# A two-stage graph network on one core: the first steps of three graphs in another sequence, with two buffers for a state; first rows by block; the last graph's turns on four banks; calls re-ordered

## Chip, cores, metric

One NeuronCore of a Trainium2 chip. The metric is the time of one execution on the device in microseconds (us), the median of three runs.

## What is computed

Sixteen graphs of 512 nodes with 128 features. Each graph goes through a layer norm with relu, then three steps of a gated graph network (messages through the adjacency matrix, then a GRU cell with the same weights in each step), a residual, a second norm with relu, and one attention layer over the neighbours with a second residual:

```python
h = jnp.maximum(_layernorm(x, axis=-1), 0.0)
for i in range(3):
    m = jnp.einsum('bnd,de->bne', h, weight[i])
    aggr = jnp.einsum('bst,bsd->btd', A, m)
    h = _gru_cell(aggr, h, w_ih, w_hh, b_ih, b_hh)
x = x + h
h = jnp.maximum(_layernorm(x, axis=-1), 0.0)
h = jnp.einsum('bsf,of->bso', h, W)
e = leaky(f_i[:, :, None] + f_j[:, None, :])
att = softmax(jnp.where(adj > 0, e, NEG), axis=2)
x = x + jnp.einsum('bij,bjo->bio', att, h)
```

## The kernel before

Everything of a graph stays on the chip: 512 nodes are four blocks of 128 (`C = 4`), and a state is held turned, as 128 features by 512 nodes (`hT`). Products with float32 operands are made as three products of high and low parts (`three`, line 1509), so each value has a `_hi` and a `_lo` tile: ScalarE or VectorE casts the high part, VectorE or GpSimd subtracts to get the low part.

The work is a pipeline written out by hand. In round i (`ITERATIONS` = 20) graph i does step 0, graph i-1 step 1, graph i-2 step 2, graph i-3 its residual and second norm, and graph i-4 the attention. A call `f(i, k, s)` therefore concerns graph i-s, and (2, 2, 1) is step 1 of graph 1. Each engine has its own list of such calls and runs it in order; semaphores tie the engines together. Rounds 5 to 12 of TensorE (6 to 13 of the others) call `full(i)`; the rounds before and after are lists of single calls.

One step on TensorE is `neighbours` (line 1516: eight 128x512 matmuls with the adjacency into bank X, waiting for `nat_lo`), three `from_state` (line 1532: three matmuls each, into R, Z and HN, from `hT_hi` and `hT_lo`) and three `from_neighbours` (line 1549: three matmuls each, into R, Z, IN, from `agg_hi` and `agg_lo`). A `turn_...` call is four 128x128 transposes: `turn_input` (line 1561) the normed input, `turn_state` (line 1573) a state, `turn_result` the state after three steps, `turn_prob` (line 1631) the attention weights. The gates in between are ScalarE's (`own_candidate`, `reset_gate`, `update_gate`, `candidate`) and VectorE's (`reset`, `before_tanh`, `keep`, `renew`, `new_state`).

Ahead of the first matmul that counts, TensorE runs 24 products of the identity (`busy`, line 1480). Between step 0 of graph 0 and step 1 of graph 0, which follows it directly, it runs 11 more (`idle(1, 1, 11)`, line 1731). Then come step 0 of graph 1, step 2 of graph 0, step 1 of graph 1, step 0 of graph 2. There is one buffer `hT[s]` for each place s of the pipeline, so a step must have read its state before the next graph's state is written there.

Graph 0's first rows get a high part in one cast of 128x512 (`natural_high0(0, 0)`, line 965) and a low part in one subtraction (line 943); `turn_input(0, 0)` writes bank X, and `neighbours(0, 0, 0)`, which writes X too, waits until ScalarE has copied X twice (`hT0_done`, `hi_done`).

At the end, the last graph's attention weights are turned in four calls `turn_prob(19, 3, c)` that share banks R and Z, so the third waits for VectorE's copy of the first. VectorE copies all four (`turned_prob`, line 1096), `attend` (line 1671) makes the products into bank IN, and `output` (line 1109) waits for all four `attend` calls before its first block:

```python
dve.wait_ge(att_mm, (i - (GB - 1)) * C)
...
own = IN if gru_done(i - 1) else G2 if last_step(i - 1) else G1
for c in range(C):
    dve.scalar_tensor_tensor(out=out_sb[i % 2][:, c], in0=own[:, c * D:(c + 1) * D], ...
```

`store` (line 238) writes the last graph in four DMAs, one for each block. The copies of graph 14's turned weights, `turned_prob(18, 2, c)`, are all ScalarE's.

## Time and profile before

| what | value |
|---|---|
| time, median of 3 runs | 447.5 us (447.25 to 450.02) |
| time of the profiled execution | 447.63 us |
| its span, first to last instruction | 445.7 us |
| mean granted TensorE clock | 0.999 |
| TensorE busy | 434.5 us (97%) |
| VectorE busy | 410.0 us (92%) |
| ScalarE busy | 369.0 us (83%) |
| GpSimd busy | 192.1 us (43%) |

The span is what the views below cover. The time of the same execution is 1.9 us more, for what lies before the first and after the last instruction. A matmul's busy time in the views is its whole passage (about 0.39 us for 128x512), while matmuls in a row start 0.23 us apart, so the rows' start times, and not their lengths, tell how fast TensorE moves.

### The profile page before, as it was taken

To read this page: it belongs to the slowest core of one execution; us is meant where nothing else is said; L and a number is where in the kernel's file an instruction comes from. 1 tells how busy PE (TensorE), PEld (TensorE's weight loads), DVE (VectorE), ACT (ScalarE), POOL (GpSimd) and SP (SyncE) were. 2 spreads that over 40 slices of the span, in tenths; PEclk is the share of its full clock that TensorE was granted. 3 is DMA by queue.
4 is the path that set the end of the run, shared out by engine and by line. 5 is a ranking of instruction groups with operands and counts; after the bars stand their busy time and mean duration, and the time that the engine had idled before them with its cause. 6 is when DMAs were issued, how large, how long until landed. Compare 5 with 4: busy or idle time off the path is not lost.

```text
span 445.7 us, 7383 instructions
## 1 busy us (share of the span) xinstructions
PE 434.5 (97%) x2280; PEld 356.7 (80%) x2280; DVE 410.0 (92%) x967; ACT 369.0 (83%) x743; POOL 192.1 (43%) x187
## 2 busy tenths in 40 slices
PE   8999999999999999999999999999999999998976
PEld 7778877778888888888888888888888788877865
DVE  4998798899999999999999999999999999899955
ACT  4467668898889898988889898898989988898782
POOL 1243225361573726547372754646274515424110
PEclk9999999999999999999999999999999999999999
DMA  8320030020303021030303003030301200000001
GB/s 322 121 94 1 1 118 2 11 108 23 122 24 119 0 84 60 25 118 26 118 1 106 38 24 119 24 120 23 114 7 53 90 2 24 0 25 0 26 24 49
DMA packets 7671, 26.37 MB, mean 59 GB/s; under 512 B 848, under 2 KB 1360, under 8 KB 5584
## 3 DMA queue, kind: packets, MB, share of 16 engines
q1 hardware_dynamic: 7632, 25.90, 15.9%
q8 instruction: 19, 0.31, 0.3%
q14 instruction: 20, 0.16, 0.1%
HBM read 21.70 MB, written 4.19 MB: 58 GB/s over the span
## 4 chain that ended last, share of the span: by engine, by line
PE 86%; DVE 6%; ACT 4%; issue 2%; POOL 0%; DVEq 0%; POOLq 0%
PE X L1528 18%; PE G L1648 5%; PE R L1512 5%; PE R L1514 5%; PE Z L1512 5%; PE R L1513 5%; PE Z L1514 4%; PE Z L1513 4%; PE X L1580 3%; PE G L1512 3%; PE G L1514 3%; PE G L1513 3%; PE HN L1512 2%; PE IN L1512 2%; PE IN L1514 2%; PE G L1668 2%
## 5 line engine op out<-in xcount | busy, mean ns | idle before, releaser
L297 POOL TENSOR_TENSOR hT_lo<-hT,hT_hi 128x512 fp32r<-128x512 f32 x43 | 58.1, 1352 | 138.3 <-ACT hT_hi L433 72.5
L1528 PE MATMUL X<-A_ring,nat_hi 128*128 128x512 f32 x192 | 77.7, 405 | 1.7 <-DVE nat_lo L985 1.6
L1528 PE MATMUL X<-A_ring,nat_lo 128*128 128x512 f32 x192 | 75.3, 392 | 0.0
L315 POOL TENSOR_TENSOR y<-h2n,wa 128x1024 f32<-128x1024 f32 x14 | 37.6, 2689 | 25.5 <-ACT h2n L489 25.4
L1528 PEld LDWEIGHTS X<-A_ring,nat_hi 128*128 128x128 f32 x192 | 36.1, 188 | 11.5 <-DVE nat_lo L985 3.6
L445 ACT CAST agg_hi<-X 128x512 fp32r<-128x512 f32 x48 | 28.3, 589 | 17.0 <-PE X L1528 16.8
L1528 PEld LDWEIGHTS X<-A_ring,nat_lo 128*128 128x128 f32 x192 | 36.1, 188 | 7.1
L527 ACT ACTIVATE e_mid<-e_mid,nmax 128x512 f32<-128x512 f32 x56 | 41.0, 742 | 0.0
L453 ACT ACTIVATE HN<-HN,bias 128x512 f32<-128x512 f32 x48 | 31.8, 663 | 6.7 <-PE HN L1514 6.7
L473 ACT ACTIVATE tz<-Z,bias 128x512 f32<-128x512 f32 x48 | 33.5, 699 | 4.5 <-PE Z L1514 3.8
L1092 DVE CUSTOM_DVE_ANT_0 e_mid<-e_mid,neg_ring 128x512 f32<-128x512 f32 x56 | 37.0, 700 | 0.0
L479 ACT ACTIVATE IN<-IN,outer_in 128x512 f32<-128x512 f32 x48 | 32.0, 666 | 5.1 <-DVE IN L1008 4.6
L1106 DVE TENSOR_TENSOR probT_lo<-G,probT_hi 128x512 fp32r<-128x512 f32 x56 | 36.0, 678 | 0.1
L463 ACT ACTIVATE tr<-R,bias 128x512 f32<-128x512 f32 x48 | 33.6, 700 | 1.7 <-PE R L1514 1.7
L1008 DVE TENSOR_TENSOR IN<-rv,IN 128x512 f32<-128x512 f32 x48 | 33.1, 689 | 1.9 <-PE IN L1514 0.9
L520 ACT ACTIVATE e_mid<-G,f 128x512 f32<-128x512 f32 x56 | 34.3, 693 | 0.0
L1024 DVE SCALAR_TENSOR_TENSOR IN<-tz,IN 128x512 f32<-128x512 f32 x48 | 32.8, 683 | 1.4 <-ACT IN L479 1.1
L991 DVE TENSOR_TENSOR agg_lo<-X,agg_hi 128x512 fp32r<-128x512 f32 x48 | 32.7, 682 | 1.4 <-ACT agg_hi L445 0.9
L1000 DVE SCALAR_TENSOR_TENSOR rv<-tr,HN 128x512 f32<-128x512 f32 x48 | 32.3, 673 | 1.9 <-ACT tr L463 1.9
L1034 DVE SCALAR_TENSOR_TENSOR hT<-kept,IN 128x512 f32<-128x512 f32 x48 | 32.5, 678 | 1.1
L288 POOL TENSOR_TENSOR nat_lo<-h,nat_hi 128x512 fp32r<-128x512 f32 x15 | 21.0, 1401 | 27.9 <-DVE nat_hi L965 21.7
L1016 DVE SCALAR_TENSOR_TENSOR kept<-tz,hT 128x512 f32<-128x512 f32 x48 | 32.7, 682 | 0.2 <-ACT tz L473 0.2
(167 smaller groups left out, 1289.9 us busy)
## 6 DMA issues: line engine op xcount, KB each, us to landing
adj_raw<-in_adj SPq DMA_DIRECT2D x16, 1024.0 KB, 5.0
x_ring<-in_x SPq DMA_DIRECT2D x16, 256.0 KB, 2.7
out_x<-out_sb SPq DMA_DIRECT2D x8, 256.0 KB, 2.0
out_x<-inner_in SPq DMA_DIRECT2D x7, 256.0 KB, 2.0
inner_in<-in_inner SPq DMA_DIRECT2D x1, 384.0 KB, 6.5
outer_in<-in_outer SPq DMA_DIRECT2D x1, 325.0 KB, 6.0
out_x<-inner_in SPq DMA_DIRECT2D x4, 64.0 KB, 1.7
```

Source lines behind the costliest of these rows:

```text
L297: pool.tensor_tensor(hT_lo[s][:], hT[s][:], hT_hi[s][:].bitcast(F32), ALU.subtract).then_inc(lo_done[s], 1)
L315: pool.tensor_tensor(y[:], h2n[:].rearrange("p c (o d) -> p c o d", o=1).broadcast_to([P, C, 2, D]), wa[:].rearrange("p (o t) d -> p o t d ...
L463: act.activation(tr[:], R[:], ACT.Tanh, bias=bias[:, 0:1], scale=0.5).then_inc(tr_done, 1)
L473: act.activation(tz[:], Z[:], ACT.Tanh, bias=bias[:, 1:2], scale=0.5).then_inc(tz_done, 1)
L520: act.activation(e(i)[:, c], (HN if gru_done(i - 1) else G0)[:], ACT.Prelu, bias=fi, alpha=SLOPE).then_inc(e_done, 1)
L527: act.activation(e(i)[:, c], e(i)[:, c], ACT.Exp, bias=nmax[:, k % 2, c:c + 1], scale=-1.0, accum_out=psums[:, k % 2, c:c + 1]).then_inc(e ...
L1092: dve.tensor_tensor_reduce(out=e(i)[:, c], in0=e(i)[:, c], in1=neg_ring[:, k, c], scale=-1.0, scalar=3.0e38, op0=ALU.add, op1=ALU.min, acc ...
L1106: dve.tensor_tensor(probT_lo[:, :, c * P:(c + 1) * P], (G1, G2)[c % 2][:].rearrange("p (j q) -> p j q", j=C), probT_hi[:, :, c * P:(c + 1) ...
L1512: pe.matmul(acc[:], w_lo, v_hi, start=start, stop=False)
L1513: pe.matmul(acc[:], w_hi, v_lo, start=False, stop=False)
L1514: return pe.matmul(acc[:], w_hi, v_hi, start=False, stop=stop)
L1528: mm = pe.matmul(X[:], part[s][:, c], A_ring[:, (k - s) % RING, c], start=(c == 0 and part is nat_hi), stop=(c == C - 1 and part is nat_lo))
```

## The change

- The sequence of the first steps is now: step 0 of graph 0, step 0 of graph 1, step 1 of graph 0, step 1 of graph 1, step 2 of graph 0, step 0 of graph 2. `idle(1, 1, 11)` is gone and `busy` has 12 products where it had 24. `steps`, `through` and `before` count semaphores by this sequence.
- `hT[0]` to `hT[2]` have two buffers each (`held(s, j)` picks one by graph number). `hT_hi[s]` stays single, and where a state of the next graph comes right behind, `state_high` waits until TensorE has used the old one.
- Graph 0's first rows: high and low part by block of 128x128 (`first_rows_high`, `first_rows_low`), and `neighbours(0, 0, 0)` waits for each block by itself. `turn_input(0, 0)` writes bank R, so `neighbours(0, 0, 0)` no longer waits for the copies of X.
- Last graph: its four turns go to R, Z, X and G0 with no wait between them; three are copied by VectorE and the last one by ScalarE; `attend` writes IN, IN, HN and G1; `output` waits block by block. Three of the four copies of graph 14's turned weights pass from ScalarE to VectorE.
- Calls are re-ordered in all lists, in `full` too.

```diff
+    def steps(i):
+        return (0, 1) if i == 1 else (1, 2, 0) if i == 2 else (2, 1, 0)
...
-        hT = [sb(f"hT{s}", [P, N]) for s in range(LAYERS + 1)]
+        hT = [[sb(f"hT{s}_{t}", [P, N]) for t in range(2 if s < LAYERS else 1)] for s in range(LAYERS + 1)]
...
             def state_high(i, k, s):
                 if on(i, s - 1):
                     act.wait_ge(h_done, through(i, s - 1))
+                    if on(i, s) and through(i, s) > through(i, s - 1):
+                        for used in (hn_mm, r_mm, z_mm):
+                            act.wait_ge(used, through(i, s))
...
+            def first_rows_high(c):
+                dve.wait_ge(h0_done, c + 1)
+                dve.tensor_copy(nat_hi[0][:, c], h0[:, c]).then_inc(first_hi_done, 1)
+
+            def first_rows_low(c):
+                dve.wait_ge(first_hi_done, c + 1)
+                dve.tensor_tensor(nat_lo[0][:, c], h0[:, c], nat_hi[0][:, c].bitcast(F32),
+                                  ALU.subtract).then_inc(first_lo_done, 1)
...
             def turned_prob(i, k, c):
-                if gru_done(i - 1):
+                if by_product(i - 1):
                     dve.wait_ge(prob_turned, (i - GB) * C + (c + 1))
-                    dve.tensor_copy(probT(i)[:, c], (R, Z)[c % 2][:]).then_inc(last_probT_done, 1)
+                    own, done = ((R, Z, X)[c], last_probT_done) if gru_done(i - 1) else (G1, probT_done)
+                    dve.tensor_copy(probT(i)[:, c], own[:]).then_inc(done, 1)
...
+                    if not gru_done(i - 1):
+                        dve.wait_ge(att_mm, (i - (GB - 1)) * C)
...
                     for c in range(C):
+                        if gru_done(i - 1):
+                            dve.wait_ge(att_mm, (i - GB) * C + max(c + 1, 2))
+                            own = (IN, IN, HN, G1)[c]
...
             def neighbours(i, k, s):
                 if on(i, s):
-                    if s == 0:
-                        pe.wait_ge(nat_lo_done[0], i + 1)
+                    if i == 0:
+                        pe.wait_ge(A_done, 1)
+                    elif s == 0:
+                        pe.wait_ge(nat_lo_done[0], i)
                         pe.wait_ge(A_done, i + 1)
                         pe.wait_ge(hT0_done, i + 1)
                         pe.wait_ge(hi_done[0], i + 1)
...
                     for c in range(C):
+                        if i == 0:
+                            pe.wait_ge(first_lo_done, c + 1)
...
             def full(i):
                 from_state(i, i % RING, 2, HN)
                 from_state(i, i % RING, 2, Z)
+                turn_state(i, i % RING, 1)
                 from_neighbours(i, i % RING, 2, Z)
-                turn_state(i, i % RING, 1)
                 from_neighbours(i, i % RING, 2, R)
+                turn_result(i, i % RING)
+                turn_prob(i, i % RING, 0)
                 from_neighbours(i, i % RING, 2, IN)
-                turn_prob(i, i % RING, 0)
-                turn_result(i, i % RING)
                 neighbours(i, i % RING, 1)
```

TensorE's list in words, by calls, for the start (before on the left, after on the right):

| before | after |
|---|---|
| busy x24, make_wa, turn_input graph 0, make_wi 0 and 1 | busy x12, make_wa, turn_input graph 0, make_wi 0, 1 and 2 |
| step 0 of graph 0 | step 0 of graph 0, with turn_input of graph 1 ahead of its from_neighbours |
| make_wi 2, idle x11, turn_state, make_wa_rows | |
| step 1 of graph 0 | step 0 of graph 1 |
| step 0 of graph 1 | step 1 of graph 0 |
| step 2 of graph 0 | step 1 of graph 1, with make_wa_rows ahead |
| step 1 of graph 1 | step 2 of graph 0 |

TensorE at the end of graph 0's step 0. Before (bank names as in the code; the last three rows open step 1 of graph 0):

```order
L1512 MATMUL Z<-agg_hi,wi_lo 128x512
L1513 MATMUL Z<-agg_lo,wi_hi 128x512
L1514 MATMUL Z<-agg_hi,wi_hi 128x512
L1495 MATMUL G2<-inner_in 128x384
L1490 MATMUL HN<-ident 128x128 x11
L1580 MATMUL X<-ident,hT1 128x128 x4
L1506 MATMUL G0<-outer_in 128x128
L1507 MATMUL G0<-outer_in 128x128
L1512 MATMUL Z<-hT_hi1,whh_lo 128x512
L1513 MATMUL Z<-hT_lo1,whh_hi 128x512
L1514 MATMUL Z<-hT_hi1,whh_hi 128x512
```

The same place of the change (`X<-ident,h0` is `turn_input` of graph 1, and `nat_hi0` are its rows):

```order
L1551 MATMUL HN<-hT_hi0,whh_lo 128x512
L1552 MATMUL HN<-hT_lo0,whh_hi 128x512
L1553 MATMUL HN<-hT_hi0,whh_hi 128x512
L1615 MATMUL X<-ident,h0 128x128 x4
L1551 MATMUL R<-agg_hi,wi_lo 128x512
...
L1553 MATMUL Z<-agg_hi,wi_hi 128x512
L1571 MATMUL X<-A_ring,nat_hi0 128x512
L1571 MATMUL X<-A_ring,nat_lo0 128x512
```

The eleven products of the identity are gone, the turn of graph 1's input stands ahead of the nine matmuls that need `agg_lo`, and step 0 of graph 1 follows them.

VectorE from the first adjacency tile on. Before:

```order
L950 TENSOR_SCALAR A_ring<-adj_raw 128x2048
L886 TENSOR_SCALAR whh_hi<-outer_in 128x256
L887 TENSOR_SCALAR whh_hi<-outer_in 128x128
L965 CAST nat_hi0<-h0 128x512
...
L979 TENSOR_TENSOR hT_lo0<-hT0,hT_hi0 128x512
L922 BN_STATS st1<-x_ring 128x6 x4
L907 SCALAR_TENSOR_TENSOR wi_lo<-G0,wi_hi 128x384
L913 COPY outer_in<-Z 128x2
L958 TENSOR_SCALAR neg_ring<-adj_raw 128x2048
L991 TENSOR_TENSOR agg_lo<-X,agg_hi 128x512
```

The change:

```order
L959 TENSOR_TENSOR nat_lo0<-h0,nat_hi0 128x128
L934 BN_STATS st1<-x_ring 128x6 x4
L954 CAST nat_hi0<-h0 128x128
L943 BN_AGGR mv1<-st1 128x2 x4
L959 TENSOR_TENSOR nat_lo0<-h0,nat_hi0 128x128 x3
L1005 TENSOR_TENSOR hT_lo0<-hT0_0,hT_hi0 128x512
L919 SCALAR_TENSOR_TENSOR wi_lo<-G0,wi_hi 128x384
L973 TENSOR_SCALAR A_ring<-adj_raw 128x2048
L1017 TENSOR_TENSOR agg_lo<-X,agg_hi 128x512
L981 TENSOR_SCALAR neg_ring<-adj_raw 128x2048
```

The statistics of graph 1's input (BN_STATS and BN_AGGR) stand ahead of `hT_lo0`, `wi_lo` and the mask (`neg_ring`) now, and the second adjacency tile ahead of `agg_lo`.

TensorE at the end of the program (G1 and G2 are the banks of graph 14's attention; the copy's destination `e_mid` marks the last graph, graph 15). Before:

```order
L1678 MATMUL G2<-hp,neg_ring 128x128 x4
L1648 MATMUL R<-ident,adj_raw 128x128 x4
L1678 MATMUL G2<-hp,neg_ring 128x128 x4
L1648 MATMUL Z<-ident,adj_raw 128x128 x4
L1678 MATMUL IN<-hp,e_mid 128x128 x4
L1648 MATMUL R<-ident,adj_raw 128x128 x4
L1648 MATMUL Z<-ident,adj_raw 128x128 x4
L1678 MATMUL IN<-hp,e_mid 128x128 x12
```

The change:

```order
L1691 MATMUL R<-ident,adj_raw 128x128 x4
L1724 MATMUL G2<-hp,neg_ring 128x128 x4
L1691 MATMUL Z<-ident,adj_raw 128x128 x4
L1691 MATMUL X<-ident,adj_raw 128x128 x4
L1724 MATMUL IN<-hp,e_mid 128x128 x4
L1691 MATMUL G0<-ident,adj_raw 128x128 x4
L1724 MATMUL IN<-hp,e_mid 128x128 x4
L1724 MATMUL HN<-hp,e_mid 128x128 x4
L1724 MATMUL G1<-hp,e_mid 128x128 x4
```

The same turns and products, with four banks for the turns and three for the products; the third turn stands one product earlier.

## Rows read from the trace of the kernel before

**Rows 1.** The page, part 1: busy us (share of the span) and instructions of TensorE.

```profile
PE 434.5 (97%) x2280; PEld 356.7 (80%) x2280; DVE 410.0 (92%) x967; ACT 369.0 (83%) x743; POOL 192.1 (43%) x187
```

**Rows 2.** Windows: stretch, length, busy (count) of each engine, PEclk, DMA share, GB/s.

```profile
1.50:5.00 3.50, 3.48 (x16) 3.49 (x17) 1.25 (x8) 0.50 (x1) 0.21 (x2) 1.00 0.96 325
5.00:8.60 3.60, 3.60 (x34) 3.60 (x34) 2.00 (x6) 1.65 (x4) 1.03 (x1) 1.00 1.00 401
100.00:343.50 243.50, 243.50 (x1271) 202.00 (x1269) 235.98 (x557) 217.62 (x443) 124.09 (x112) 1.00 0.17 60
444.00:445.70 1.70, 0.00 (x0) 0.00 (x0) 0.00 (x0) 0.00 (x0) 0.00 (x0) 0.88 0.23 66
```

**Rows 3.** Timeline of TensorE, 1 to 22 us: start, length, instruction, idle before.

```profile
1.51 7.25 PE L1484 MATMUL IN<-ident 128*128 128x128 f32 x48 [1.51 <-POOL ident L265]
...
14.90 0.39 PE L1512 MATMUL R<-agg_hi,wi_lo 128*128 128x512 f32 x1
...
16.96 0.81 PE L1495 MATMUL G<-inner_in 128*128 128x384 f32 x2
17.60 2.62 PE L1490 MATMUL HN<-ident 128*128 128x128 f32 x22
20.12 0.66 PE L1580 MATMUL X<-ident,hT 128*128 128x128 f32 x4
...
21.31 0.50 PE L1512 MATMUL Z<-hT_hi,whh_lo 128*128 128x512 f32 x1
```

**Rows 4.** Timeline of VectorE, 10 to 15 us.

```profile
10.60 0.69 DVE L979 TENSOR_TENSOR hT_lo<-hT,hT_hi 128x512 fp32r<-128x512 f32 x1 [0.53 <-ACT hT_hi L427]
...
12.00 0.54 DVE L907 SCALAR_TENSOR_TENSOR wi_lo<-G,wi_hi 128x384 fp32r<-128x384 f32 x1
...
12.52 1.21 DVE L958 TENSOR_SCALAR neg_ring<-adj_raw 128x2048 bf16<-128x2048 int32 x1
...
14.25 0.36 DVE L931 BATCH_NORM_AGGREGATE mv<-st 128x2 f32<-128x6 f32 x4
```

**Rows 5.** Timelines of ScalarE and GpSimd at the start, and line 288 in all.

```profile
6.26 1.65 ACT L409 ACTIVATE h<-x_ring,off,rstd 128x128 f32<-128x128 f32 x4 [4.25 <-DVE off L936]
...
14.71 1.07 POOL L274 TENSOR_SCALAR ve<-mv 128x4 f32<-128x4 f32 x1 [8.68 <-DVE mv L931]
...
17.25 0.25 POOL L282 TENSOR_SCALAR off<-mr 128x4 f32<-128x4 f32 x1
...
L288 POOL TENSOR_TENSOR nat_lo<-h,nat_hi x15: 1290/1301/2327, 23.7 to 370.6; 128x512 fp32r<-128x512 f32 x15
```

**Rows 6.** Timeline of TensorE, where five steps of graphs 0 and 1 are done.

```profile
48.13 0.39 PE L1528 MATMUL X<-A_ring,nat_hi 128*128 128x512 f32 x1
```

**Rows 7.** Timeline of TensorE, 80 to 95 us, the two longest stops there.

```profile
84.19 0.51 PE L1528 MATMUL X<-A_ring,nat_hi 128*128 128x512 f32 x1 [0.55 <-DVE nat_lo L985]
...
92.38 0.47 PE L1512 MATMUL HN<-hT_hi,whh_lo 128*128 128x512 f32 x1 [0.16 <-DVE rv L1000]
```

**Rows 8.** A round of the middle: ScalarE and TensorE at 211 to 213 us.

```profile
211.61 0.21 ACT L527 ACTIVATION_READ_ACCUMULATOR e_mid<-e_mid,nmax 128x1 f32 x1
...
212.90 0.60 PE L1648 MATMUL G<-ident,e_mid 128*128 128x128 f32 x4
```

**Rows 9.** Timelines of the last 14 us: TensorE, ScalarE, VectorE, SyncE's DMA issues.

```profile
430.93 1.05 PE L1678 MATMUL G<-hp,neg_ring 128*128 128x128 f32 x8
...
438.55 2.84 PE L1678 MATMUL IN<-hp,e_mid 128*128 128x128 f32 x24
...
432.87 0.64 ACT L535 COPY neg_ring<-G 128x512 f32<-128x512 f32 x1
...
437.12 0.27 ACT L527 ACTIVATION_READ_ACCUMULATOR adj_raw<-adj_raw,nmax 128x1 f32 x1
...
441.49 1.13 DVE L1120 SCALAR_TENSOR_TENSOR inner_in<-IN,rsum,x 128x128 f32<-128x128 f32 x4 [0.55 <-DVE rsum L1113]
...
441.87 2.00 SPq L246 DMA_DIRECT2D out_x<-inner_in  x4
```

More of the change, by code:

```diff
@@ L1722, in _ @@
             make_wi(1)
+            make_wi(2)
             neighbours(0, 0, 0)
@@ L1729, in _ @@
             from_neighbours(0, 0, 0, Z)
-            make_wi(2)
-            idle(1, 1, 11)
-            turn_state(1, 1, 1)
-            make_wa_rows()
-            from_state(1, 1, 1, Z)
-            neighbours(1, 1, 1)
-            from_state(1, 1, 1, R)
-            from_state(1, 1, 1, HN)
-            from_neighbours(1, 1, 1, R)
-            turn_input(1, 1)
-            from_neighbours(1, 1, 1, IN)
-            from_neighbours(1, 1, 1, Z)
             neighbours(1, 1, 0)
@@ L1744, in _ @@
             from_state(1, 1, 0, HN)
+            from_state(1, 1, 0, Z)
             from_neighbours(1, 1, 0, R)
+            turn_state(1, 1, 1)
+            from_neighbours(1, 1, 0, IN)
+            from_neighbours(1, 1, 0, Z)
+            neighbours(1, 1, 1)
+            from_state(1, 1, 1, Z)
+            from_state(1, 1, 1, R)
+            from_state(1, 1, 1, HN)
+            turn_state(2, 2, 1)
+            from_neighbours(1, 1, 1, R)
+            from_neighbours(1, 1, 1, IN)
+            from_neighbours(1, 1, 1, Z)
+            make_wa_rows()
+            neighbours(2, 2, 1)
+            from_state(2, 2, 1, Z)
+            from_state(2, 2, 1, HN)
+            from_state(2, 2, 1, R)
             turn_state(1, 1, 2)
-            from_neighbours(1, 1, 0, IN)
-            from_state(1, 1, 0, Z)
-            from_neighbours(1, 1, 0, Z)
+            from_neighbours(2, 2, 1, Z)
+            from_neighbours(2, 2, 1, R)
+            from_neighbours(2, 2, 1, IN)
             neighbours(2, 2, 2)
@@ L1753, in _ @@
             from_state(2, 2, 2, R)
-            turn_state(2, 2, 1)
+            turn_input(2, 2)
             from_neighbours(2, 2, 2, IN)
@@ L1757, in _ @@
             from_neighbours(2, 2, 2, R)
-            neighbours(2, 2, 1)
-            from_state(2, 2, 1, Z)
-            from_state(2, 2, 1, HN)
-            from_state(2, 2, 1, R)
-            turn_input(2, 2)
-            from_neighbours(2, 2, 1, Z)
-            from_neighbours(2, 2, 1, R)
-            from_neighbours(2, 2, 1, IN)
             neighbours(2, 2, 0)
```

579 lines of the change are left out of this document (298 added, 281 removed).

## Prediction

> **What bounds the kernel now.** I read four views in this order: the page's busy times, the windows, the timelines of the first 50 us, and those of the last 14 us. The page [rows 1] shows TensorE busy for 434.5 us of 445.7, VectorE for 410.0. The windows show where TensorE's missing 11.2 us are not: from 100 to 343.5 us it is busy for 243.50 of 243.50 us, and VectorE for 235.98 [rows 2]. So in the middle TensorE sets the pace, and a call list in another sequence can gain nothing there. What is to be had lies before 100 us and in the last stretch. Note that a busy row can be filler. TensorE's first 7.25 us are 48 passes over the identity, and from 17.60 to 20.12 us it runs 22 more [rows 3]: it stands full in the busy count and does nothing. Two stops follow in the stretch from 80 to 95 us, one for `nat_lo`, one for `rv` [rows 7]. At the end VectorE's last four blocks (1.13 us) and SyncE's four DMA issues (2.00 us) stand behind its last product [rows 9].
>
> **Start, up to the turn of graph 1's input.** Before, `from_neighbours` of graph 0 begins at 14.90 [rows 3]. In the change `turn_input` of graph 1 stands ahead of it, and that needs all of graph 1's normed rows: VectorE's mean, GpSimd's scale, ScalarE's four activations. Before, the mean starts at 14.25 behind `hT_lo` (10.60, after 0.53 us of idling, to the next start about 11.21), `wi_lo`, a copy, the mask and `agg_lo`, which take 12.00 to 14.25 [rows 4]. All of that now stands behind it: 14.25 - 2.25 - 0.61 - 0.53 = 10.86 us. Three of the four low blocks go behind it too (estimate -0.5), the finer cutting of rows costs a little (estimate +0.2), and the mean itself takes 0.3: done at 10.9. GpSimd needed from 14.61 (mean done) to 17.50 for the scale [rows 5], 2.9 us; that gives 13.8. ScalarE's four activations take 1.65 [rows 5], and the turn 0.44: the turn ends at 15.9. `agg_lo` is ready before that: its queue on VectorE is the same as before with one adjacency tile (about 1.1 us) in place of the mask, so about 14.3. So `from_neighbours` starts at 15.9, 1.0 us later than before, with the turn of graph 1 (0.44) and make_wi(2) (16.96 to 17.60, 0.64) already done. The halved warm-up is no gain by itself: 16 slow passes fit in 1.5 to 5.0 us [rows 2], 8 fast ones take the next 0.9, and from 5.9 TensorE waits for the weights, which it could not use earlier either. The first rows by block bring `neighbours` of graph 0 forward by half a microsecond at most, and `agg_lo` at 14.3 swallows that.
>
> **Start, from there to the end of five steps.** Both kernels have finished steps 0, 1, 2 of graph 0 and 0, 1 of graph 1 at one place: before at 48.13 [rows 6]. From 14.90 that is 33.23 us. Out of them come the filler and the waits around it: 16.96 to 21.31 is 4.35 us [rows 3], of which 0.64 is make_wi, and 0.95 a turn and make_wa_rows; 2.76 us are empty. A further 0.64 + 0.44 were done early. That leaves 33.23 - 2.76 - 1.08 = 29.4 us. Small breaks of before (five of 0.12 to 0.2, together about 0.8 us) may go, and new ones come. First, step 0 of graph 1 waits for its `nat_lo` on GpSimd: rows at 15.4, cast 0.6, subtraction 1.3 to 2.3 [rows 5], so 17.3 to 18.3 against 17.9 for TensorE. I take 18.3, a wait of 0.4, since the mask is on VectorE just then; the instance of 2.3 us in this trace ran beside such a 128x2048 VectorE instruction. That the two engines share their access to SBUF is what the Trainium skill says (GPSIMD Engine Reference, Key points); without it the wait would be nil. Then graph 0's chain (gates, `new_state` at about 22.8, cast, `nat_lo` at 25.0) meets TensorE at 24.7: 0.3. And `turn_state` of graph 0 waits for `agg_lo` of graph 1's step 1: 0.25. The new wait in `state_high` holds ScalarE until the last `from_neighbours` of the step; `update_gate` stands behind it and would wait for the same matmuls, so it costs the gates one cast (0.6 us) that alternation of graphs covers. New waits 0.95, old ones gone 0.8: 29.5. End at 15.9 + 29.5 = 45.4, against 48.13: **-2.8 us**. Bounds: if no new wait appears, -3.9; if each of the five steps waits for its own chain as step 1 of graph 0 did before, all 2.76 us come back and the late start of 1.0 less the 1.08 done early is left, about 0.
>
> **50 to 100 us.** The two stops of rows 7 cost, by start times, 0.7 and 0.4 us. `natural_low(4, 0, 1)` now stands ahead of `before_tanh(4, 0, 2)` and its turn ahead of a `from_neighbours`, both about 0.7 us earlier. `from_state(4, 0, 0, HN)` stands behind `neighbours(4, 0, 0)` (eight matmuls, 1.8 us) and finds `rv` done. I take **-0.7 us** of the 1.1, since calls are moved in all lists. Bounds: -1.5 (the smaller stops go too) and +1.0 (VectorE, denser now, is late somewhere).
>
> **The rounds from 5 to 13.** In `full`, TensorE's `turn_result` and `turn_prob` come 0.7 us earlier, ahead of the IN product. Nothing is removed, TensorE has no gap [rows 2]: **0**. Below nothing is excluded, as there is no idle time; above it is the rival C.
>
> **The end.** Last products: before, eight `attend` (0.89 each) and six turns (0.44) run from 430.93 to 441.39 (438.55 + 2.84) [rows 9]: 10.5 us for 9.8 of work (three `attend` are the 2.84 us row less a matmul's passage; a turn is 0.44 by start times). Graph 14's second turn is moved into a hole before `values`, so `neighbour_terms` comes some 0.35 us earlier and the series starts at 430.6; the waits within it, the longest 0.34 for a copy of ScalarE's, go, since VectorE copies. ScalarE, whose last exponential ended at 437.39 [rows 9], loses three copies of about 0.48 (a row is 0.64 long) and would end by 436.2, before TensorE wants it (about 437.3). The copy of the last turn then is ScalarE's, beside products 1 and 2. So the last product ends at 430.6 + 9.8 + 0.1 = 440.5. Behind it now stands one block of `output` (about 0.3) instead of four (1.13), and one DMA issue instead of four: before, the last issue began at 441.87 + 2.00 - 0.43 = 443.4; now at about 441.0. **-2.4 us.** Bounds: -1.2 if VectorE, which gets three copies more, holds the scores up; -3.0 if more of the earlier waits go.
>
> **Sum.** 447.63 (the profiled execution) - 2.8 - 0.7 - 0 - 2.4 = 441.7 us. The median of the runs shown, 447.5, differs by 0.1, which I leave out.
>
> **Rivals.**
> A. The clock falls at the start. TensorE stands from 5.9 to 7.6, and is thinly used up to 11 us. What rows show: the first passes ran at half rate (16 in 3.5 us, then 34 in 3.6) [rows 2], that is 1.2 and then 2.4 GHz, and at the end the granted clock fell only at about 445.3 (0.88 in the last 1.7 us), 3.9 us after the last matmul [rows 2, 9]. The longest stop here is 1.8 us; against that, much of the stretch is weak. The Trainium skill (TensorE: Matmul & The Clock Gate, HAM oscillation) says that waits between bursts of matmuls bring the array back to half rate; by it the halved warm-up is the risky part of the change. Price by rows: as long at half rate as at first, 3.5 us, is 1.7 us of lost matmuls, and twice as long 3.5; part of it hides behind the wait for the turn at 15.9. Time 443.4 to 445, say 444.0.
> B. The start is bound by the chain of one graph after all. VectorE runs nearly without a break there, and it has the same work less 2.8 us. If half of the empty 2.76 us comes back and the middle gives nothing, the gain is 1.4 + 0 + 2.4: 443.8.
> C. Slower: VectorE becomes the bound in the rounds. It is busy 235.98 of 243.5 us, so with a round of some 26 us it has 0.8 us to spare in each. A re-ordered call that makes VectorE wait longer than that (the place is `turn_prob` ahead of IN, which waits for the last `output`, with `before_tanh` behind IN) lengthens all nine rounds. From 0.66 us of lost time per round on, the sum's 5.9 us are gone; at 1.2 us: 447.63 - 5.9 + 10.8 = 452.5. Against it: in the round shown, the exponential that `turn_prob` waits for is done at 211.83, and the turn stood at 212.90 [rows 8]; its new place (0.69 earlier for the IN product, 0.44 later for `turn_result`) is 212.65, 0.8 us behind it.
>
> **How the numbers follow.** Forecast 0.70, A 0.10, B 0.15, C 0.05. The range 439.6 to 444.8 takes the bounds of start and end in part (all the low ends would give 447.63 - 3.9 - 1.5 - 3.0 = 439.2) and holds A and B. One per cent, about what a measurement of this kernel can tell from no change, is 4.5 us: below 443.0. The forecast is there in most of its width (0.66 of its 0.70), A and B in small part (0.05): faster 0.71. Same 0.24, slower 0.05.
>
> **What would show it.** Right: no rows of `idle` near 17 us, five steps done at about 45.4, `turn_input` of graph 1 starting at 15.4; the window of the rounds full; four DMA issues of the last graph spread, the last at about 441.0 less the shift of all before it (3.5 us). Wrong: matmuls of 512 columns 0.46 us apart between 9 and 20 us (A); stops of TensorE named after `nat_lo` or `hT` before 45 us of more than 2 us in all (B); any idle TensorE in the rounds (C); a last product that waits for VectorE's copies.

## The result and the profile after

The changed kernel takes 444.84 us (median of 12 runs, 442.27 to 446.68) where the kernel before takes 449.52 (12 runs beside them, 447.25 to 450.02): a ratio of 0.9906, with an interval of 0.9889 to 0.9923. By the ratio that is 4.2 us less; the two medians lie 4.7 us apart. 5.9 us were forecast, from 447.63 to 441.7. The measured 444.84 lies just above the range of 439.6 to 444.8, and the gain stays just under the one per cent that the forecast counted on with a chance of 0.71. The profiled execution took 446.68 us, with a span of 443.7 and a mean granted clock of 0.992; it is the slowest of the 12.

The twelve executions differ, and go by their granted clock for the most part: three at 0.999 or 1.000 (442.27 to 443.48 us, spans 440.2 to 440.8), seven at 0.996 (median 444.95) and two at 0.992 (444.58 and 446.68). So two traces are read here: that of the profiled execution, and that of the same kernel run again (e9_after_again below), whose profiled execution has a clock of 1.000, a span of 439.8 and a time of 442.64.

The windows of the profiled execution (columns as in [rows 2]):

```profile
16.00:20.00 4.00, 3.08 (x10) 2.59 (x11) 1.06 (x1) 3.76 (x8) 1.28 (x1) 0.57 0.85 316
100.00:343.50 243.50, 243.50 (x1277) 203.61 (x1276) 238.28 (x561) 219.73 (x448) 116.33 (x112) 1.00 0.17 61
422.00:430.00 8.00, 5.95 (x32) 4.93 (x31) 6.03 (x25) 4.99 (x13) 1.26 (x2) 0.79 0.09 33
```

The window of the rounds, 100 to 343.5 us, is as full as before [rows 2], TensorE busy for 243.50 of 243.50 us, but with six instructions more in it. Two stretches have a granted clock that is not 1.00: 16 to 20 us (0.57) and 422 to 430 us (0.79).

The start, TensorE's timeline of that execution:

```profile
1.51 5.24 PE L1523 MATMUL IN<-ident 128*128 128x128 f32 x24 [1.51 <-POOL ident L273]
7.22 0.38 PE L1539 MATMUL Z<-outer_in 128*128 128x2 f32 x2 [0.46 <-DMA outer_in<-in_outer]
...
14.19 0.40 PE L1553 MATMUL HN<-hT_hi,whh_hi 128*128 128x512 f32 x1
16.93 1.12 PE L1615 MATMUL X<-ident,h 128*128 128x128 f32 x4 [2.34 <-ACT h L417]
17.69 0.78 PE L1551 MATMUL R<-agg_hi,wi_lo 128*128 128x512 f32 x1
18.27 0.63 PE L1552 MATMUL R<-agg_lo,wi_hi 128*128 128x512 f32 x1
18.69 0.63 PE L1553 MATMUL R<-agg_hi,wi_hi 128*128 128x512 f32 x1
...
20.23 0.39 PE L1551 MATMUL Z<-agg_hi,wi_lo 128*128 128x512 f32 x1
20.45 0.39 PE L1552 MATMUL Z<-agg_lo,wi_hi 128*128 128x512 f32 x1
...
20.91 0.39 PE L1571 MATMUL X<-A_ring,nat_hi 128*128 128x512 f32 x1
...
48.27 0.39 PE L1571 MATMUL X<-A_ring,nat_hi 128*128 128x512 f32 x1
```

The turn of graph 1's input starts at 16.93 behind a stop of 2.34 us for ScalarE's rows; 15.4 was forecast. From 18.27 to 19.97 the products are 0.43 us apart, half rate (1.2 GHz), and from 20.23 on 0.23 apart again. Step 0 of graph 1 starts at 20.91 (forecast 18.3), and the five steps are done at 48.27, level with the 48.13 of [rows 6]. From 20.91 on that is 27.4 us; the forecast had 27.1.

Why the rows are late, GpSimd's and VectorE's timelines of the same execution:

```profile
10.72 0.34 POOL L282 TENSOR_SCALAR ve<-mv 128x4 f32<-128x4 f32 x1 [4.56 <-DVE mv L943]
11.15 2.31 POOL L284 TENSOR_TENSOR rstd<-ve,halves 128x4 f32<-128x4 f32 x1
13.54 0.20 POOL L288 TENSOR_TENSOR mr<-mv,rstd 128x4 f32<-128x4 f32 x1
13.82 1.36 POOL L290 TENSOR_SCALAR off<-mr 128x4 f32<-128x4 f32 x1
...
12.20 1.22 DVE L973 TENSOR_SCALAR A_ring<-adj_raw 128x2048 fp32r<-128x2048 int32 x1
13.34 0.68 DVE L1017 TENSOR_TENSOR agg_lo<-X,agg_hi 128x512 fp32r<-128x512 f32 x1
13.94 1.22 DVE L981 TENSOR_SCALAR neg_ring<-adj_raw 128x2048 bf16<-128x2048 int32 x1
```

GpSimd's four instructions make the scale of the rows. `rstd` takes 2.31 us and `off` 1.36 for four numbers a partition; `off` took 0.25 before [rows 5]. Look at the ends: `rstd` ends at 13.46 and VectorE's adjacency, a 128x2048 tile, at 13.42; `off` ends at 15.18 and the mask at 15.16. From the end of VectorE's mean (10.26, 0.37 long, so 10.63) to the end of `off` it is 4.55 us, where 2.9 was forecast.

The end, the same execution's timelines of TensorE, VectorE and SyncE's issues:

```profile
438.24 1.06 PE L1724 MATMUL IN<-hp,e_mid 128*128 128x128 f32 x8
439.13 1.06 PE L1724 MATMUL HN<-hp,e_mid 128*128 128x128 f32 x8
440.03 1.06 PE L1724 MATMUL G<-hp,e_mid 128*128 128x128 f32 x8
...
439.44 0.61 DVE L1151 SCALAR_TENSOR_TENSOR inner_in<-IN,rsum,x 128x128 f32<-128x128 f32 x2
440.23 0.35 DVE L1151 SCALAR_TENSOR_TENSOR inner_in<-HN,rsum,x 128x128 f32<-128x128 f32 x1 [0.18 <-PE HN L1724]
441.12 0.35 DVE L1151 SCALAR_TENSOR_TENSOR inner_in<-G,rsum,x 128x128 f32<-128x128 f32 x1 [0.54 <-PE G L1724]
...
439.82 2.02 SPq L254 DMA_DIRECT2D out_x<-inner_in  x4
```

Where four output blocks stood in a row behind the last product [rows 9], three now run beside the products. From the last product's end to the span's end it is 443.7 - 441.09 = 2.6 us, where it was 445.7 - 441.39 = 4.3.

The account by starts of `neighbours` calls that stand at the same place in both kernels, in us, minus meaning earlier than before:

| up to | before | after, profiled (0.992) | after, again (1.000) |
|---|---|---|---|
| five steps done | 48.13 | 48.27 (+0.1) | 46.81 (-1.3) |
| first of the rounds | 128.69 | 129.10 (+0.4) | 126.30 (-2.4) |
| past the rounds | 334.55 | 333.82 (-0.7) | 331.06 (-3.5) |
| last step of graph 15 | 410.26 | 409.78 (-0.5) | 407.01 (-3.3) |
| end of the span | 445.7 | 443.7 (-2.0) | 439.8 (-5.9) |

These are single executions. In e3_pool_free and e4_pool_free_again, which are one kernel, the first `neighbours` starts at 9.97 and at 10.46 and the five steps are done at 45.47 and 45.96: half a microsecond at the start is not to be read.

### The profile page after: what moved, and what is told of

The parts are those of the page before. It is cut to its first block, busy times and chain, and to the rows that moved or that the text cites. A ratio compares the mean times of both kernels' runs of the same rounds, so it can differ in the third digit from the quotient of the medians.

```text
span 443.7 us, 7299 instructions
## 1 busy us (share of the span) xinstructions
PE 430.8 (97%) x2234; PEld 355.3 (80%) x2234; DVE 412.4 (93%) x975; ACT 368.8 (83%) x741; POOL 189.2 (43%) x187
## 3 DMA queue, kind: packets, MB, share of 16 engines
q1 hardware_dynamic: 7632, 25.90, 15.9%
## 4 chain that ended last, share of the span: by engine, by line
PE 83%; DVE 7%; ACT 3%; issue 2%; DMA 2%; POOL 2%; DVEq 0%; ACTq 0%
PE X L1571 18%; PE G L1691 6%; PE R L1551 4%; PE R L1553 4%; PE R L1552 4%; PE Z L1553 4%; PE Z L1551 4%; PE Z L1552 4%; PE G L1553 3%; PE G L1551 3%; PE G L1552 3%; PE X L1625 3%; PE G L1711 2%; PE IN L1551 2%; PE HN L1551 2%
## 5 line engine op out<-in xcount | busy, mean ns | idle before, releaser
L1042 DVE SCALAR_TENSOR_TENSOR kept<-tz,hT 128x512 f32<-128x512 f32 x48 | 33.8, 703 | 0.1
L1691 PE MATMUL G<-ident,e_mid 128*128 128x128 f32 x224 | 31.3, 273 | 0.8 <-DVE probT_lo L1133 0.5
```

Source lines behind the costliest of these rows:

```text
L1042: dve.scalar_tensor_tensor(out=kept[:], in0=tz[:], scalar=1.0, in1=held(s, i - s)[:], op0=ALU.add, op1=ALU.mult).then_inc(kept_done, 1)
L1691: mm = pe.transpose(own[:, j * P:(j + 1) * P], e(i)[:, c, j * P:(j + 1) * P], ident[:])
```

## The experiments

The first theory: at the start the stop of 2.3 us is followed by a fall of the clock, and both eat the gain. The second: GpSimd's scale is slow because VectorE's 128x2048 instructions hold it, and without that the start gives what was forecast. The rival of both is that the order of the steps itself brings nothing; no experiment takes back the order alone, so its own share is not shown. Medians, with the executions at a granted clock of 0.999 or more out of all, and the start of `neighbours` after five steps in the profiled one:

| kernel | median us | ratio (interval) | at full clock | five steps |
|---|---|---|---|---|
| e1_fill | 441.75 | 0.9848 (0.9831 to 0.9865) | 4 of 5 | 46.86 |
| e2_turn_last | 442.90 | 0.9870 (0.9847 to 0.9893) | 3 of 5 | 46.65 |
| e3_pool_free | 440.91 | 0.9823 (0.9808 to 0.9839) | 4 of 4 | 45.47 |
| e5_busy24 | 443.34 | 0.9882 (0.9865 to 0.9899) | 3 of 4 | 48.53 |
| e4_pool_free_again | 442.15 | 0.9858 (0.9827 to 0.9890) | 3 of 6 | 45.96 |
| e6_outputs_together | 443.97 | 0.9894 (0.9861 to 0.9926) | 3 of 6 | 45.32 |
| e7_pair_back | 445.33 | 0.9923 (0.9901 to 0.9945) | 6 of 6 | 45.22 |
| e8_terms_later | 440.88 | 0.9822 (0.9798 to 0.9847) | 5 of 5 | 45.19 |
| e9_after_again | 443.89 | 0.9888 (0.9868 to 0.9909) | 2 of 5 | 46.81 |
| e10_pair_forward | 447.22 | 0.9981 (0.9963 to 1.0000) | 2 of 12 | 48.60 |
| e11_before_busy12 | 446.98 | 0.9966 (0.9953 to 0.9979) | 4 of 12 | 47.50 |
| e12_fill_end | 442.03 | 0.9852 (0.9828 to 0.9877) | 3 of 4 | 45.28 |
| e13_fill_end_small | 440.56 | 0.9841 (0.9823 to 0.9859) | 4 of 4 | 45.21 |
| e14_fill_both | 440.36 | 0.9835 (0.9820 to 0.9851) | 5 of 5 | 45.26 |

The kernels ran in four groups: e1, e2, e3, e5; then e4, e6, e7, e8; then e9 to e12; then e13 and e14. Each ratio is taken against the kernel before of the same group, whose medians are 449.02, 449.46, 448.77 and 448.04, so kernels of different groups are compared by their ratios or by their spans. How often the clock falls differs by group as well: the kernel before shows 0.996 or less in 6 of 9, 7 of 11, 4 of 23 and 0 of 9 executions.

**e1_fill**: ten identity products in TensorE's stop.

```diff
             from_state(0, 0, 0, HN)
+            fill(10)
             turn_input(1, 1)
```

> The changed kernel with ten products of the identity (128x128, into bank IN) ahead of turn_input of graph 1, where TensorE stood 2.3 us (14.6 to 16.9). Theory 1 (the start loses its gain to that stop and to the clock that falls to 1.2 GHz at its end): the clock stays up in the start, matmuls of 512 columns from 17 to 20 us are 0.23 us apart and not 0.43, step 0 of graph 1 starts about 1.1 us earlier (20.9 to about 19.8), and the median is 1.0 to 1.5 us below the changed kernel's, with fewer runs at a granted clock under 0.998. Rival (the fall of the clock has nothing to do with the stop, or the chain behind hides it): same median, same clocks.

The turn starts at 16.93, as without the filler, and no product behind it is at half rate. TensorE's timeline:

```profile
14.41 2.39 PE L1528 MATMUL IN<-ident 128*128 128x128 f32 x20
16.93 0.66 PE L1620 MATMUL X<-ident,h 128*128 128x128 f32 x4
17.34 0.48 PE L1556 MATMUL R<-agg_hi,wi_lo 128*128 128x512 f32 x1
17.65 0.40 PE L1557 MATMUL R<-agg_lo,wi_hi 128*128 128x512 f32 x1
```

Five steps are done at 46.86, 1.4 us before the fallen execution: that is the price of one fall at the start. That the filler kept the clock up is not shown by this: the same kernel without it (e9_after_again) has a profile without a fall too, with five steps done at 46.81.

**e2_turn_last**: the turn of graph 1 behind the three `from_neighbours` of graph 0.

```diff
-            turn_input(1, 1)
             from_neighbours(0, 0, 0, R)
             from_neighbours(0, 0, 0, IN)
             from_neighbours(0, 0, 0, Z)
+            turn_input(1, 1)
```

> The changed kernel with turn_input of graph 1 behind the three from_neighbours of graph 0, not ahead of them. Theory 1: TensorE works from 14.4 to 16.5 in place of standing, the stop shrinks to about 0.5 us, step 0 of graph 1 starts at about 19.2 in place of 20.9 (then ScalarE's cast of graph 1's state is last), the median is 1.5 to 2 us lower. Rival (GpSimd's late scale delays graph 1's chain, wherever the turn stands): step 0 of graph 1 starts at 20 us or later, the median falls by less than 1 us.

The products fill the stop, but behind the turn TensorE waits 1.64 us for ScalarE's casts, and step 0 of graph 1 starts at 19.09 against 19.38 in the undisturbed execution of the changed kernel. The wait moves, and 0.2 to 0.3 us are won, less than the half microsecond by which two starts of one kernel can differ: the place of the turn was not the fault, the late rows were.

**e3_pool_free** and **e4_pool_free_again**: VectorE's adjacency of graph 1 and the mask of graph 0 come after GpSimd's scale; `x_stats(2, 2)` takes their place.

```diff
             wi_low(0)
-            adjacency(1, 1)
-            neighbours_low(0, 0, 0)
-            mask(0, 0)
             x_stats(2, 2)
+            neighbours_low(0, 0, 0)
+            adjacency(1, 1)
+            mask(0, 0)
             mask(1, 1)
```

> The changed kernel with VectorE's second adjacency tile and first mask (128x2048 each) behind agg_lo of graph 0, and the statistics of graph 2's input ahead of it, so that GpSimd's scale for graph 1 runs beside neither. Theory 2 (GpSimd's scale took 4.5 us, not 2.9, because its instructions ran beside these two): the power takes 1.0 us and not 2.3, the last small instruction 0.25 and not 1.36, graph 1's rows are ready at about 14.8 and not 16.9, TensorE's stop falls from 2.3 us to under 0.8, step 0 of graph 1 starts at about 18 us, the clock stays up in the start, and the median is 2.5 to 3.5 us below the changed kernel's. Rival (GpSimd is slow there for another reason, the first activations or the DMAs): the scale still ends after 14.5 us and the time is unchanged.

> The kernel of e3_pool_free once more, as the base that the three kernels beside it are read against. If the ratio of the first time stands for the kernel and not for one chip, it is 0.980 to 0.984 again; the span 438.0 to 439.0, five steps done at about 45.5, the granted clock 1.00 in every run. If the full clock of the first time was luck, some runs show less than 0.998 and are 1.3 to 2 us longer.

GpSimd's and TensorE's timelines of e3_pool_free:

```profile
12.02 1.01 POOL L284 TENSOR_TENSOR rstd<-ve,halves 128x4 f32<-128x4 f32 x1
13.11 0.20 POOL L288 TENSOR_TENSOR mr<-mv,rstd 128x4 f32<-128x4 f32 x1
13.40 0.25 POOL L290 TENSOR_SCALAR off<-mr 128x4 f32<-128x4 f32 x1
...
15.39 0.66 PE L1615 MATMUL X<-ident,h 128*128 128x128 f32 x4 [0.74 <-ACT h L417]
...
17.96 0.39 PE L1571 MATMUL X<-A_ring,nat_hi 128*128 128x512 f32 x1
```

`rstd` is back to 1.01 us and `off` to 0.25, with VectorE as busy as before but with other instructions (the statistics of graph 2 and `agg_lo`). The scale is done at 13.65 (forecast 13.8), the turn starts at 15.39 (forecast 15.4), step 0 of graph 1 at 17.96 (18.3), and five steps are done at 45.47 (45.4). So the second theory holds: this price was wrong in the start, and with it set right the forecast times are met, though not all for the forecast's reasons, as e5 shows for the warm-up. In the repeat the scale runs from 11.34 to 14.20, again 2.9 us, and five steps are done at 45.96. The repeat has spans of 439.0 to 439.5 in four runs, 440.4 in one and 442.9 in one (clock 0.992). So the full clock of all four first executions was partly luck.

**e5_busy24**: the changed kernel with the warm-up of 24 products as before.

```diff
-                for _ in range(12):
+                for _ in range(24):
```

> The changed kernel with 24 products in the warm-up, as before. If the halved warm-up is what lets the clock fall at 16.5 us, the fall goes and the median is about 1.2 us lower. If the stop of 2.3 us is the cause, clocks and time stay as in the changed kernel, or the time is up to 0.5 us longer, since the warm-up now ends after the weights are there.

The same stop of 2.3 us is there, and in the profiled execution no product behind it is slow. But the first `neighbours` starts at 11.66 instead of 9.98, and five steps are done at 48.53, so in a profile without a fall the longer warm-up costs 1.7 us (48.53 against 46.81), where the expectation allowed half a microsecond. VectorE's timeline shows the way:

```profile
9.73 0.16 DVE L925 COPY outer_in<-Z 128x2 f32<-128x2 f32 x1 [1.54 <-PE Z L1539]
```

In the changed list this copy, which waits for TensorE's first product behind the warm-up, stands ahead of the split of the weights and of graph 1's statistics; in the kernel before it stood behind `wi_lo` and waited for nothing. 0.8 of the 1.7 us are this execution's, whose 48 passes took 8.06 us where those of before took 7.25 [rows 3]. Three of four executions are at full clock, with spans of 441.3 to 441.6. Four are too few to say whether the shorter warm-up has a part in the falls; this rival stays open.

**e11_before_busy12**: the kernel before with the warm-up halved, nothing else.

> The kernel BEFORE the change with the warm-up halved to 12 products, nothing else. Theory (a halved warm-up alone is harmless where no stop of 2 us follows): five steps done within 0.3 us of 48.1, the granted clock 1.00 up to 50 us, the time within 0.5 us of before. Rival (the halved warm-up alone is enough for the clock to fall at the start): matmuls of 512 columns over 0.4 us apart somewhere between 9 and 25 us, the time 1.3 to 2 us longer.

The first `neighbours` starts at 10.11 (10.64 before), five steps are done at 47.50, 0.6 us sooner where 0.3 was allowed, and the difference stays to the end (409.70 against 410.26 at graph 15's last step). By the ratio the time is 1.5 us less (0.9 to 2.1), more than the 0.5 that the expectation allowed. No product before 50 us is slow. The clock of this profile falls once, at 426.4 to 429.7 us (0.50), behind a stop of 1.38 us in the tail. So the halved warm-up by itself is a gain, and this trace shows no fall at the start; 5 of its 12 executions have a clock of 0.996 or less, against 4 of 23 of the kernel before beside it, and where those fell is not known.

**e6_outputs_together**: e3_pool_free with the last graph's blocks of output waiting for all four products.

```diff
-                            dve.wait_ge(att_mm, (i - GB) * C + max(c + 1, 2))
+                            dve.wait_ge(att_mm, (i - (GB - 1)) * C)
```

> e3_pool_free with the last graph's four output blocks waiting for all four products, as in the kernel before; turns, copies and banks stay as changed. Theory (the end gains by blocks: last product to the span's end 2.6 us in the changed kernel, 4.35 before): the stretch from the last product's end to the span's end grows by 1.3 to 1.8 us, the time by 1.3 to 1.8 against e4_pool_free_again. Rival (the transfer alone sets the end, and the blocks leave together anyway): within 0.4 us of it.

VectorE's, TensorE's and SyncE's timelines:

```profile
435.81 1.06 PE L1724 MATMUL G<-hp,e_mid 128*128 128x128 f32 x8
...
437.01 0.61 DVE L1151 SCALAR_TENSOR_TENSOR inner_in<-IN,rsum,x 128x128 f32<-128x128 f32 x2 [1.93 <-PE G L1724]
...
437.38 2.00 SPq L254 DMA_DIRECT2D out_x<-inner_in  x4
```

From the last product's end (436.87) to the span's end (441.3) it is 4.4 us, and 2.75 in e4_pool_free_again (436.25 to 439.0): the blocks are worth 1.7 us. By medians the difference is 1.8, by the spans at full clock 1.0 to 1.5 (440.0 to 441.0 against 439.0 to 439.5).

**e7_pair_back** and **e10_pair_forward**: the round is 0.17 us shorter than before, which was not forecast. In the kernel before, the R product with the neighbours' sum stands directly behind the R product with the state. TensorE's and VectorE's timelines of the kernel before, in one round:

```profile
172.96 0.40 PE L1514 MATMUL R<-hT_hi,whh_hi 128*128 128x512 f32 x1
173.24 0.50 PE L1512 MATMUL R<-agg_hi,wi_lo 128*128 128x512 f32 x1
173.58 0.39 PE L1513 MATMUL R<-agg_lo,wi_hi 128*128 128x512 f32 x1
...
173.24 0.19 PEld L1512 LDWEIGHTS R<-agg_hi,wi_lo 128*128 128x128 f32 x1 [0.31 <-DVE agg_lo L991]
...
172.50 0.68 DVE L991 TENSOR_TENSOR agg_lo<-X,agg_hi 128x512 fp32r<-128x512 f32 x1
```

`agg_lo` ends at 173.18, and the product waiting for it would be due at 173.19. Its weight load (PEld) waits for the same semaphore and starts at 173.24 together with it; the load of the product before it started a product ahead. Starts are 0.28 and 0.34 us apart there where 0.23 is usual: 0.16 us lost, in a row that the windows count as busy.

```diff
                 from_state(i, i % RING, 0, R)
+                from_neighbours(i, i % RING, 0, R)
                 from_state(i, i % RING, 0, Z)
-                from_neighbours(i, i % RING, 0, R)
```

This is e7_pair_back, on e3_pool_free; e10_pair_forward is the opposite swap on the kernel before.

> e3_pool_free with one pair in TensorE's rounds swapped back: from_neighbours(i, 0, R) ahead of from_state(i, 0, Z), nothing else. Theory (in the kernel before, agg_lo ends as this product is due, so its weight load is no longer hidden: 0.28 and 0.34 us between starts where 0.23 is the rule): the round grows from 25.58 to 25.74 us, 0.16 in each of nine, 1.4 us in all, the time 1.2 to 1.5 us above e4_pool_free_again. Rival (the shorter round comes from turn_state, turn_result and turn_prob, which also moved, or from the other engines' lists): the round stays at 25.58, the time within 0.3 us.

> The kernel BEFORE the change with one pair of TensorE's rounds as in the change: from_state(i, 0, Z) ahead of from_neighbours(i, 0, R). Theory (agg_lo comes 0.05 us late for that product and uncovers its weight load): the round falls from 25.74 to about 25.58 us, the time by 1.2 to 1.5 us. Rival (in before's lists something else sets the round, so the break moves to another row): round 25.70 or more, time within 0.4 us.

e10_pair_forward: seven rounds from 129.08 to 308.37, 25.61 us each, against 25.75 before (128.69 to 308.96). That is 1.0 us of the 1.2 by which the changed kernel is shorter over the same seven (129.10 to 308.20), as the theory said. The time shows it less clearly: 0.8 us by the ratio, where 1.2 to 1.5 were expected, with an interval that just reaches 1. e7_pair_back: the round is not 25.74 but 26.19 us, the time 3.2 us longer; neither theory had that. TensorE's timeline:

```profile
169.53 0.40 PE L1553 MATMUL R<-hT_hi,whh_hi 128*128 128x512 f32 x1
170.25 0.50 PE L1551 MATMUL R<-agg_hi,wi_lo 128*128 128x512 f32 x1 [0.33 <-DVE agg_lo L1017]
```

0.72 us between the starts. In the changed kernel VectorE works off one `probT_lo` (0.60 us) ahead of `agg_lo`, and both of them behind it before. The moved product is what pays for that: the edits on the two engines belong together, and VectorE's without TensorE's costs 0.6 us a round.

**e8_terms_later**: e3_pool_free with `neighbour_terms(17, 1)` behind the second half of the weighted sum, where a new stop of 1.1 us for `f` stood at 399.4.

```diff
-            neighbour_terms(17, 1)
             weighted_sum(16, 0, 2, 4)
+            neighbour_terms(17, 1)
```

> e3_pool_free with neighbour_terms(17, 1) behind the second half of the weighted sum of graph 13, as before, so that TensorE does not stop 1.1 us for f at 399.4. Theory (the stop is lost time on the path): neighbour_terms starts about 0.3 us later than now, but the project call behind it about 1.1 us earlier, and the time falls by 0.3 to 0.8 us. Rival (the chain from f through the scores to the exponentials sets the last 40 us, TensorE's stop is only where it shows): no gain, within 0.3 us, or up to 0.4 us slower.

From five steps done to the span's end it is 438.5 - 45.19 = 393.3 us, and 393.0 and 393.2 in the two executions without it. No gain: the stop for `f` is gone, and TensorE stops for 1.32 us before 404.25 instead, waiting for ScalarE's `uT`. That fits the rival, by which the chain from `f` on sets this part. The medians (440.88 here, 442.15 for e4_pool_free_again) differ by the falls of the clock in the latter; e3_pool_free, the same kernel, has 440.91.

**e9_after_again**:

> The changed kernel once more, as it is. Theory (its start falls to half rate in most executions, its stop of 1.27 us for the load of x at 61 us was one execution's): turn_input of graph 1 again 2.3 us late at about 16.9, the rows' scale on GpSimd over 4 us, five steps done at 48.3 with the clock fallen at the start and at 46.8 without; no stop of over 1 us between 55 and 70 us; mean granted clock 1.000, 0.996 or 0.992 with spans of about 440.3, 442.3 and 443.7. Rival (the stop at 61 us belongs to the changed order): it is there again, and the calls of 60 to 85 us are a us late again.

TensorE's timeline of its start:

```profile
16.81 0.65 PE L1615 MATMUL X<-ident,h 128*128 128x128 f32 x4 [2.34 <-ACT h L417]
17.22 0.48 PE L1551 MATMUL R<-agg_hi,wi_lo 128*128 128x512 f32 x1
17.53 0.40 PE L1552 MATMUL R<-agg_lo,wi_hi 128*128 128x512 f32 x1
...
19.38 0.39 PE L1571 MATMUL X<-A_ring,nat_hi 128*128 128x512 f32 x1
```

GpSimd's rows are again 2.31 and 1.37 us long, and the stop is 2.34 again, but this time without a fall. So the stop belongs to the kernel, and whether the clock falls behind it differs from execution to execution. In the first profile TensorE also stopped for 1.28 us before 63.16, since a load of x took 5.0 us where it takes 2.5 here; the stop is not there again. Only e12_fill_end shows a smaller one at that place (0.44 us, the load 4.2 us long).

**e12_fill_end, e13_fill_end_small, e14_fill_both**: identity products in the stops of the tail on top of e3_pool_free, and in e14 in the 0.9 us ahead of the turn at the start too.

```diff
+            fill(5)
             project(17, 1)
+            fill(6)
             turn_prob(18, 2, 0)
```

> e3_pool_free with 5 identity products in TensorE's stop before project(17, 1) and 12 in the stop of 1.7 us before the first turn of graph 14 in the tail (both at 418 to 422 us), into the bank Z, which nobody reads there. Theory (the second place where the clock falls is behind these stops, at 422 to 430 us): no run under a mean clock of 0.998, median at the level of the best runs so far (440.5 to 441), ratio 0.980 to 0.982. Rival (the falls have another cause): one run in three at 0.996 again, 1.3 to 2 us longer than the others.

> e12_fill_end with 6 identity products in the longer stop instead of 12 (each is two passes of 0.11 us: 12 of them filled 2.7 us of a stop of 1.6, which made that kernel 1.2 us longer). Theory (the falls of the tail come behind the stops at 419 to 423 us): span 438.5 to 439.0 as in e3_pool_free, no run below a mean clock of 0.998, median 440.5 to 441.2. Rival (the falls have another cause or place): one run in three or four at 0.996 and 1.3 to 2 us longer, as in e4_pool_free_again and e12_fill_end.

> e13_fill_end_small with 3 more identity products (0.7 us) in the stop of 0.9 us ahead of turn_input of graph 1 at 14.5 us. Theory (with the stops at both places filled the clock does not fall in any run): every run at 0.999 or 1.000, median 440.5 to 441.2, none above 442. Rival (falls elsewhere): as in e13_fill_end_small, some runs at 0.996.

In e12_fill_end the second filler had 12 products, 24 passes, and lasts 2.7 us in a stop of 1.6; the span is 440.2 us, 1.2 longer than that of e4_pool_free_again, and one of its four executions is at 0.996. With 6 (e13, e14) the filler fits: spans of 438.4 to 438.9 in eight of nine executions, the same as those of e3_pool_free without any filler (438.4 to 438.7). TensorE's timeline of e14_fill_both:

```profile
14.35 0.83 PE L1533 MATMUL IN<-ident 128*128 128x128 f32 x6
15.24 0.66 PE L1625 MATMUL X<-ident,h 128*128 128x128 f32 x4
...
418.74 1.27 PE L1528 MATMUL Z<-ident 128*128 128x128 f32 x10
419.85 1.06 PE L1721 MATMUL G<-outer_in,uT 128*128 128x128 f32 x8
420.75 1.50 PE L1528 MATMUL Z<-ident 128*128 128x128 f32 x12
422.29 0.63 PE L1701 MATMUL G<-ident,adj_raw 128*128 128x128 f32 x4
```

All nine executions of e13 and e14 have a clock of 0.999 or more, where the changed kernel had 5 of 17. Against e3_pool_free, e4 and e8, 12 of 15, nine are too few to prove that the fillers did it, and the kernel before, run beside them, shows 0.996 or less in none of nine executions either. e14_fill_both, at 440.36 us (440.30 to 440.83), is the steadiest of all, but not shown to be faster than e3_pool_free: the ratios are 0.9835 and 0.9823.

## Why the prediction was wrong, point by point

**GpSimd's scale: the step of the start that failed.** It was taken as 2.9 us from a row of before, while the change puts it beside other work of VectorE. It took 4.55, since it ran beside an adjacency and a mask. From there the turn was 1.5 us late, and in an execution at full clock the start gives -1.3 us instead of -2.8. e3_pool_free removes just this and reaches all of the start's forecast times within 0.4 us, its repeat the last of them within 0.6. The trace of before had a hint: [rows 5] show `ve` at 1.07 us for four numbers a partition, beside a mask. The prediction used the sharing for `nat_lo`, 0.4 us, and not for the step that had four GpSimd instructions on the path. The Trainium skill (SBUF — State Buffer, Who interferes with whom) says that between GpSimd and a `tensor_scalar` of VectorE in a two-port mode, whichever issues first holds the shared access for its whole instruction and the other is blocked entirely. The trace agrees on the blocking: both long instructions end 0.02 to 0.04 us after VectorE's. It does not show the order: GpSimd's rows start first, `off` by 0.12 us, and still end last.

**The clock at the start: rival A, given a chance of 0.10.** Its sign was products 0.46 us apart between 9 and 20 us; they are 0.43 apart from 18.27 to 19.97. The price forecast was 1.7 us and more, of which some would hide; the two profiles of the changed kernel differ by 1.5 us at the five steps. So for one fall at the start the price was right. The reason given was not: TensorE was to stand from 5.9 to 7.6, but its warm-up ended at 6.75 and it stood for 0.46 us; the fall came behind the stop of 2.34 us, which the prediction did not have and which comes from the first error. 12 of 17 executions of the changed kernel have a mean clock of 0.996 or 0.992, so falls were far more common than a chance of 0.10. Where the unprofiled ones fell is not known. That the stop brings the fall on is likely and not shown: the kernels that keep the 2.3 us (the changed one and e5) are at full clock in 8 of 21 executions, those that stop for less than 1 us there or fill the stop in 37 of 45, but the groups differ, as said above, and e5 and e9 have the stop without a fall in their profiles.

The second fall of the profiled execution, at 426.2 to 429.6 us (0.50), lies behind a stop that the change did not make. It begins where this stop ends:

```profile
426.46 1.09 PE L1691 MATMUL G<-ident,adj_raw 128*128 128x128 f32 x4 [1.38 <-DVE inner_in L1151]
```

The kernel before has the same stop of 1.38 us, ahead of 427.05, and so have e6_outputs_together and e11_before_busy12, whose profiles fall at this very place, at 422.3 and 426.4 us. The kernel before falls too, but less often than the changed one: 17 of the 52 executions beside the experiments have a mean clock of 0.996 or less.

**The halved warm-up** was called no gain. In the kernel before it gives 0.6 us (e11), and in the changed one 0.9 to 1.7 us hang on it (e5), since VectorE's list now waits for the product behind the warm-up. The working said that TensorE waits for the weights from 5.9 on; in the changed kernel they are there at 7.2, while before the 48 passes ran until 8.76 [rows 3]: there was something to win behind that point. So a part of what the start gained is the warm-up's: with 24 products and the late scale, e5 is done with five steps at 48.53, no sooner than the kernel before.

**50 to 100 us**: -0.7 forecast, -1.1 measured up to the first round, at full clock. The two stops of [rows 7], 0.7 and 0.4 us by start times, shrank to one of 0.55 us, for GpSimd's `hT_lo`.

**The rounds**: 0 forecast, -1.1 measured. The working read "busy 243.50 of 243.50" as full. A product that is released 0.05 us late has its weight load beside it and not ahead of it, delays the next one too, and still counts as busy. Rival C, VectorE as the bound, did not come.

**The end**: -2.4 forecast, -2.65 at full clock, of it 1.7 from the blocks by e6. In the profiled execution the fall in the tail left -1.5.

**The sum.** At full clock the span is 5.9 us shorter, as forecast, but that is luck: errors of opposite sign cancel, +1.5 at the start, -0.4 up to the rounds, -1.1 in them, +0.2 between them and graph 15's last step, and -0.25 at the end. Two slips of the working are small: 45.4 against 48.13 is 2.7 and not 2.8, and the lower bound of the start, 15.9 + 29.4 - 0.8, gives -3.6 and not -3.9. What the measured 4.2 us lack lies in two places that the sum put at nothing. Most executions carry a fall (2.2 us between the medians at 0.999 and more and at 0.996), which the kernel before has partly too. And the time outside the span is 2.6 us in the median of the changed kernel's executions and 1.8 to 1.9 before. Why it is longer stays open. In the five kernels that add products of the identity to the changed one (e1, e5, e12, e13, e14) it is 1.75 to 1.93 us in all 22 executions, in the other changed ones 1.7 to 3.5: so the lower medians of the filled kernels are partly this, and not work saved.

## What to carry to other kernels

A duration from a trace holds for what ran beside it: before an operation of GpSimd is moved, look at which instructions of VectorE will stand beside it, and compare their ends. A window that is busy for all of its length can still hide waits, so read the distance between starts against the usual one. Filler that fits into a stop of TensorE cost nothing here (e13, e14), and filler that is longer than the stop was paid in full (e12); whether it keeps the clock up is not shown. And when calls are re-ordered, look at what each engine's first wait now hangs on: the warm-up was off VectorE's path before the change and on it after.
